# One block for embedding and attention: where the first expert weights are split, and when the first scores begin

## The diff under test

`prepare` and `attend` share one block: an engine that is through with `prepare` goes on into `attend` without the barrier. `prepare` loads and splits `fc2_w` alone; `fc1_w` is loaded behind it (six experts in `prepare`, eight behind the gates, two during attention), and its 32 pieces are split one per tile during attention, the high half on ScalarE and the low half on VectorE. Three small steps of the layer norm go from GpSimd to VectorE, and the second power of the norm goes behind the gathers and diagonals. TensorE's segment sums of a group are issued one step earlier, ahead of the bias sums. The features (scores projected, squared, normed, turned, padded) of tile 0, and those of tile 1 as far as the norm, are made in the last steps of `prepare` (`EARLY = 2`). `vaug` is cleared by GpSimd instead of VectorE. Several buffers of `prepare` lie in the half of `W1` that is filled later.

```diff
-        block = ctx.enter_context(nc.Block())          # one in prepare, one in attend
+            block = att.enter_context(nc.Block())      # one for both
...
+EARLY = 2
...
+    def high(act, h):
+        e, c = h // 2, h % 2
+        wait_loaded(act, e)
+        if h >= 4:
+            act.wait_ge(s.w1_lo, h - 3)
+        act.activation(v["W1"][:, e, 2 * c, :], raw(e, c), ACT.Copy, scale=WS).then_inc(s.w1_hi, 1)
+    def low(dve, h):
+        e, c = h // 2, h % 2
+        r = (slice(0, P), slice(0, HI1))[c]
+        dve.wait_ge(s.w1_hi, h + 1)
+        dve.scalar_tensor_tensor(v["W1"][r, e, 2 * c + 1, :], raw(e, c)[r], WS, v["W1"][r, e, 2 * c, :],
+                                 ALU.mult, ALU.subtract).then_inc(s.w1_lo, 1)
...                                                     # prepare, SyncE
             def load(e, sem):
-                sp.dma_start(raw1(e, 0), v.fc1_w[e][0:P]).then_inc(sem, 16)
-                for part in range(2):
-                    sp.dma_start(raw1(e, 1)[part * HI1:(part + 1) * HI1], v.fc1_w[e][P:D]).then_inc(sem, 16)
                 sp.dma_start(raw2(e), v.fc2_w[e].rearrange("(k p) n -> p k n", p=P)).then_inc(sem, 16)
...
+            for e in range(E - 2):
+                if e == E // 2 - 2:
+                    sp.wait_ge(s.gates_ok, 1)
+                first.loads(sp, e, (first.sems.ld_w1, first.sems.ld_w1b)[e >= E // 2 - 2])
...                                                     # prepare, GpSimd
-                pool.tensor_tensor(r2[:], rs[:], rs[:], ALU.mult).then_inc(s.r2_ok, 1)
-                pool.tensor_tensor(m2[:], r2[:], var, ALU.mult).then_inc(s.m2_ok, 1)
-                pool.tensor_scalar(m2e[:], m2[:], 1e-6, None, ALU.add).then_inc(s.m2e_ok, 1)
+            def second_norm(i):
                 pool.wait_ge(s.m2e_ok, done(i))
+                pool.wait_ge(s.xs_ok, prev(i, G))
                 pool.tensor_tensor(p2[:], m2e[:], v.neghalf[:, 0:G], ALU.pow).then_inc(s.p2_ok, 1)
...
+            for n in range(EARLY):
+                key.norms(pool, n)
...                                                     # prepare, ScalarE
-                first_hi(n - 1)
                 second_scaled(n - 1)
...
+                if n == STEPS - 3:
+                    key.squares(act, 0)
+                if n == STEPS - 1:
+                    key.powers(act, 0)
+                    key.squares(act, 1)
...                                                     # prepare, TensorE
+                if n == STEPS - 3:
+                    key.project(pe, 0)
+                for i in (0, 1) if n == 0 else ():
+                    segments(i)
...
+                if 1 <= n < NG - 1:
+                    segments(n + 1)
                 bias_sums(n)
...
+                if n == STEPS - 1:
+                    key.project(pe, 1)
...                                                     # prepare, VectorE
+                    dve.tensor_tensor(r2[:], rs[:], rs[:], ALU.mult).then_inc(s.r2_ok, 1)
+                    dve.tensor_tensor(m2[:], r2[:], mv[:, :, 1], ALU.mult).then_inc(s.m2_ok, 1)
+                    dve.tensor_scalar(m2e[:], m2[:], 1e-6, None, ALU.add).then_inc(s.m2e_ok, 1)
...
-                first_lo(n - 1)
...
+                if n == STEPS - 3:
+                    key.sums(dve, 0)
+                if n == STEPS - 2:
+                    key.normed(dve, 0)
+                    key.turned(dve, 0, 0)
...
             product_of(0)
+            key.padded(dve, 0, 0)
             phase_of(1)
+            key.sums(dve, 1)
...                                                     # attend, GpSimd
-            pool.memset(fpad[:], 0.0).then_inc(s.a_zero, 1)
+            pool.wait_ge(ready.h, ready.all_h)
+            pool.memset(vaug[:], 0.0).then_inc(s.a_zero, 1)
             pool.memset(state[:], 0.0).then_inc(s.a_zero, 1)
...                                                     # attend, ScalarE, tile(3): behind the square, ahead of op
+                    first.high(act, n)
...                                                     # attend, TensorE
+            pe.wait_ge(ready.params, ready.all_params)
+            pe.wait_ge(ready.centred, E)
+            pe.wait_ge(ready.bias, 1)
...                                                     # attend, VectorE: behind og, ahead of den
+                if tile(3):
+                    first.low(dve, tile(3)[0])
```

More of the change, by code:

```diff
@@ L210, in program @@
             wproj = sbuf(att, "wproj", [HD, 2, 2, D], F16)
+            key = features(nc, sbuf, sems, bank, att, locals())
+            first = first_weights(nc, sems, locals())
+            block = att.enter_context(nc.Block())
             with ExitStack() as emb:
+                pos = sbuf(emb, "pos", [P, NG, D])
+                segw = sbuf(emb, "segw", [NB * NSEG, NB, D])
+                hotT = sbuf(emb, "hotT", [NB * NSEG, NG * P])
+                seg_hot = sbuf(emb, "seg_hot", [P, NG, NB, NSEG])
+                tok_id = sbuf(emb, "tok_id", [P, NG, NB], I32)
                 params = sbuf(emb, "params", [P, NT, 4 * H])
@@ L214, in program @@
                 wreso = sbuf(emb, "wreso", [P, 4 * H])
-                pos = sbuf(emb, "pos", [P, NG, D])
                 temp = sbuf(emb, "temp", [P, 1])
[L217 to L220, removed]
+                ready = prepare(nc, sbuf, sems, prime, bank, locals())
             attend(nc, sbuf, sems, prime, bank, locals())
@@ L236, in halves, with features, project, squares @@
     return w.rearrange("(k d) n -> d k n", k=2)
+EARLY = 2
+def features(nc, sbuf, sems, bank, ctx, v):
+    v = named("Shared", v)
+    NQ, hf = 2 * H, DH // 2
+    QK = bank[0]
+    ssum = sbuf(ctx, "ssum", [P, NQ])
+    ms = sbuf(ctx, "ms", [P, NQ])
+    rn = sbuf(ctx, "rn", [P, NQ])
+    qn = sbuf(ctx, "qn", [P, 2, H, DH])
+    t1 = sbuf(ctx, "t1", [P, 2, H, DH])
+    rot = sbuf(ctx, "rot", [P, NQ, DH])
+    ex = sbuf(ctx, "aex", [P, NQ * DH])
+    sq = sbuf(ctx, "asq", [P, NQ * DH])
+    minus1 = sbuf(ctx, "minus1", [P, 1])
+    fpad = sbuf(ctx, "fpad", [P, 2, NQ, 2 * DH])
+    s = sems("a_pad", "a_qk", "a_sq", "a_sum", "a_ms", "a_rn", "a_qn", "a_t1", "a_t2", "a_rot", "a_exp", "a_fp",
+             "a_supd")
+    def project(pe, n):
+        pe.wait_ge(s.a_qn, done(n) - 1)
+        for j, (a, c) in enumerate(PAIRS):
+            mm = pe.matmul(QK[:, 0:2 * D], v.latT[:, a, bass.ds(n * P, P)], v.wlat[:, c, 0:2 * D],
+                           start=(j == 0), stop=(j == 2))
+        mm.then_inc(s.a_qk, 1)
+    def squares(act, n):
+        act.wait_ge(s.a_qk, done(n))
+        act.wait_ge(s.a_sum, done(n) - 1)
+        act.activation(sq[:], QK[:, 0:2 * D], ACT.Square).then_inc(s.a_sq, 1)
+    def sums(dve, n):
+        dve.wait_ge(s.a_sq, done(n))
+        dve.wait_ge(s.a_ms, done(n) - 1)
+        dve.tensor_reduce(ssum[:], sq[:].rearrange("p (h d) -> p h d", d=DH), AX.X, ALU.add).then_inc(s.a_sum, 1)
+    def norms(pool, n):
+        wait_alone(pool, s.a_sum, done(n))
+        pool.tensor_scalar(ms[:], ssum[:], 1.0 / DH, 1e-6 * WS * WS, ALU.mult, ALU.add).then_inc(s.a_ms, 1)
+        pool.wait_ge(s.a_ms, done(n))
+        pool.wait_ge(s.a_qn, done(n) - 1)
+        pool.tensor_tensor(rn[:], ms[:], v.neghalf[:, 0:NQ], ALU.pow).then_inc(s.a_rn, 1)
+    def normed(dve, n):
+        dve.wait_ge(s.a_rn, done(n))
+        qk = QK[:, 0:2 * D].rearrange("p (h d) -> p h d", d=DH)
+        dve.tensor_tensor(qn[:].rearrange("p a h d -> p (a h) d"), qk,
+                          rn[:].rearrange("p (h u) -> p h u", u=1).broadcast_to([P, NQ, DH]),
+                          ALU.mult).then_inc(s.a_qn, 1)
+    def turned(dve, n, i):
+        dve.wait_ge(s.a_qn, done(n))
+        def table(k):
+            return v.rope[:, k, :, bass.ds(i, 1), :].broadcast_to([P, 2, H, DH])
+        dve.tensor_tensor(t1[:], qn[:], table(0), ALU.mult).then_inc(s.a_t1, 1)
+        dve.tensor_tensor(qn[:], qn[:], table(1), ALU.mult).then_inc(s.a_t2, 1)
+        dve.wait_ge(s.a_t1, done(n))
+        dve.wait_ge(s.a_t2, done(n))
+        a = t1[:].rearrange("p a h d -> p (a h) d")
+        c = qn[:].rearrange("p a h d -> p (a h) d")
+        dve.scalar_tensor_tensor(rot[:, :, 0:hf], a[:, :, 0:hf], 1.0, c[:, :, hf:],
+                                 ALU.add, ALU.add).then_inc(s.a_rot, 1)
+        dve.scalar_tensor_tensor(rot[:, :, hf:], a[:, :, hf:], 1.0, c[:, :, 0:hf],
+                                 ALU.add, ALU.add).then_inc(s.a_rot, 1)
+    def powers(act, n):
+        act.wait_ge(s.a_fp, done(n) - 1)
+        act.wait_ge(s.a_rot, done(n, 2, 1))
+        act.activation(ex[:], rot[:].rearrange("p h d -> p (h d)"), ACT.Exp, bias=minus1[:, 0:1]).then_inc(s.a_exp, 1)
+    def padded(dve, n, slot):
+        dve.wait_ge(s.a_rot, done(n, 2, 1))
+        dve.wait_ge(s.a_exp, done(n))
+        if n >= 2:
+            dve.wait_ge(s.a_supd, done(n) - 2)
+        dve.scalar_tensor_tensor(fpad[:, slot, :, 0:DH], ex[:].rearrange("p (h d) -> p h d", d=DH), 1.0,
```

(190 more changed lines are left out.)

90 lines of the change are left out of this document (24 added, 66 removed).

## The program it belongs to

```python
h = token_table[x] + segm_table[seg] + pos
x = layernorm(h)
xn = rmsnorm(x) * ln_w;  latent = silu(xn @ w_comp)            # 4096 x 128
q, k, v = split(latent @ w_qkv)                                # 12 heads of 16
q_f, k_f = elu(rope(rmsnorm(q))) + 1, elu(rope(rmsnorm(k))) + 1
gate = clip(1.2 * sigmoid(amp * amp * cos(phase - phase) * temperature) - 0.1, 0.05, 0.95)
state = running sum over tokens of k_f v^T * gate, with a decay
x = x + rmsnorm(q_f @ state / den) @ w_proj * silu(latent @ w_outgate)
h = h + x + gated_ffn(rmsnorm(x))
h = h + sum over experts e of c[t, e] * (ln(gelu(xf @ fc1_w[e] + fc1_b[e])) @ fc2_w[e] + fc2_b[e])
```

## The kernel as it stood

| | before |
|---|---|
| time, median of 3 runs | 1018.42 us (1017.43 to 1019.74) |
| the profiled execution's own time | 1016.75 us |
| its span | 1014.8 us |
| busy: PE, DVE, ACT, POOL | 820.1, 741.5, 585.6, 682.9 us |
| mean granted TensorE clock | 0.94 |
| `prepare`: VectorE's last gate instruction ends | 127.15 us |
| `attend`: steady steps | 8.81 us each |
| `attend`: last instruction ends | 437.4 us |

### Profiler output for the unedited kernel

One profiled execution on the slowest core, in us unless ns is written; L12 is line 12 of the kernel. 1 busy time (PEld: TensorE's weight loads), 2 busy tenths in 40 slices (PEclk: granted clock), 3 DMA queues, 4 the chain that ended last, 5 costly groups with the idle time before them and its releaser, 6 DMA issues. The chain is left out here.

```text
span 1014.8 us, 25383 instructions
## 1 busy us (share of the span) xinstructions
PE 820.1 (81%) x7323; PEld 585.3 (58%) x7323; DVE 741.5 (73%) x2381; ACT 585.6 (58%) x1327; POOL 682.9 (67%) x928
## 2 busy tenths in 40 slices
PE   2998448888888988749889883689999999999762
PEld 1565337777777777625655552556666666666541
DVE  4599748888888888635788776677876776777872
ACT  2487724444444444356656643377777777777881
POOL 6688057777777777420477767547788777777795
PEclk9999859999999999959999995799999999999995
DMA  8971000000000000010122325445454555541772
GB/s 149 274 190 32 2 1 2 1 2 2 2 2 1 3 2 2 1 48 22 64 104 89 125 110 150 153 90 107 109 104 113 118 115 115 115 96 41 215 215 69
DMA packets 130969, 80.09 MB, mean 79 GB/s; under 512 B 87386, under 2 KB 124854, under 8 KB 130838
## 3 DMA queue, kind: packets, MB, share of 16 engines
q1 hardware_dynamic: 118490, 51.84, 20.9%
q0 software_dynamic: 11488, 26.56, 9.3%
q10 hardware_dynamic: 860, 0.08, 0.1%
HBM read 26.92 MB, written 32.83 MB: 59 GB/s over the span
## 5 line engine op out<-in xcount | busy, mean ns | idle before, releaser
L2095 PE MATMUL bank<-W,hT 128*128 (+1 forms) x1278 | 134.9, 251 | 27.6 <-ACT hT L2147 11.0
L2095 PEld LDWEIGHTS bank<-W,hT 128*128 128x128 f16 x1278 | 100.1, 99 | 75.4 <-issue 37.4
L2347 DVE BATCH_NORM_STATS2 est<-h 128x6 f32<-128x384 f32 x142 | 79.3, 558 | 79.4 <-ACT h L2139 77.4
L2004 POOL DMA_INDIRECT y_tok<-y,dest_i x110 | 119.6, 1087 | 23.3 <-issue 20.6
L977 POOL TENSOR_TENSOR rn<-ms,neghalf 128x24 f32<-128x24 f32 x32 | 133.4, 4168 | 2.7
L2082 PE MATMUL bank<-W,exT 128*128 (+1 forms) x590 | 120.4, 336 | 7.1 <-issue 4.0
L1315 POOL DMA_INDIRECT x_rows<-xp,slot_i x96 | 96.3, 1003 | 33.9 <-issue 26.4
L2139 ACT ACTIVATE h<-bank 128x384 f32<-128x384 f32 x142 | 69.5, 489 | 48.8 <-PE bank L2082 47.4
L2000 POOL TENSOR_TENSOR ers<-eva,neghalf 128x1 f32<-128x1 f32 x142 | 83.3, 586 | 11.9 <-POOL eva L1992 0.2
L2147 ACT ACTIVATE hT<-bank 128x384 f16<-128x384 f16 x142 | 69.5, 489 | 37.3 <-PE bank L2115 32.4
L1496 PE MATMUL bank<-xnT,w 96*128 96x512 f16 x384 | 87.9, 388 | 2.0 <-ACT xnT L1469 2.0
(11 more groups left out here) (322 smaller groups left out, 1971.4 us busy)
## 6 DMA issues: line engine op xcount, KB each, us to landing
x1buf<-y_tok SPq DMA_DIRECT2D x32, 288.0 KB, 3.8
x_rows<-xp SPq DMA_DIRECT2D x8, 512.0 KB, 2.9
W<-in_L_ffn_fc_w SPq DMA_DIRECT2D x14, 288.0 KB, 6.0
out<-hbuf SPq DMA_DIRECT2D x32, 96.0 KB, 2.2
W<-in_L_ffn_fc_w SPq DMA_DIRECT2D x14, 192.0 KB, 5.3
W<-in_L_ffn_fc_w SPq DMA_DIRECT2D x28, 96.0 KB, 5.5
x_rows<-zero SPq DMA_DIRECT2D x16, 128.0 KB
exT<-x_rows SPq DMA_TRANSPOSE x118
```

The costliest lines, as they stand in the source:

```text
L2004: pool.indirect_dma_start(v.y_tok, bass.IndirectOffsetOnAxis(ap=dest_i[:, k:k + 1], axis=0), y[:, k % 4, :], None).then_inc(e_out[k % 4], 16)
L2095: mm = pe.matmul(YP[m][:, 0:D], hT[:, m, a, c * P:(c + 1) * P], w[:, b, c, :], start=(j == 0 and c == 0), stop=(j == 2 and c == FK - 1))
L2347: dve.bn_stats(st[:, m, :], h[:, m, :]).then_inc(s.e_st, 1)
```

## On the chip

The edit hardly moved the run time (+0.42%).

| | before | after |
|---|---|---|
| time, median of 6 runs each | 1018.78 us (1017.43 to 1019.74) | 1022.58 us (1019.22 to 1024.06) |
| ratio of the times, 95% interval | | 1.0042 [1.0022, 1.0061] |
| span of the profiled execution | 1014.8 us | 1020.5 us |
| busy: PE, DVE, ACT, POOL | 820.1, 741.5, 585.6, 682.9 us | 825.0, 744.2, 590.7, 684.3 us |
| mean granted TensorE clock | 0.94 | 0.933 |

A forecast was written before the change was run, and what follows sets the result against it. It took the first stage as bound by weight waits until about 40 us, then by full VectorE and TensorE. Gains of 12 (start), 3 (later steps), 7 (opening), less 3 (tail) and 1 (attention), gave 18 us: 1000 us, range 988 to 1009.

The forecast's parts named there:

- the first stage's later steps become 3 us shorter over six steps: First stage after its start: TensorE holds the step near 9.5 us against 10.2, VectorE takes small norm steps; 3 us less.
- The start gains 12 us: Start of first stage, waiting for weights until about 40 us: half the weight traffic removed, segment sums freed; 12 us less.
- The tail costs 3 us: End of the first stage: early features and perhaps two more table loads cost about 3 us.
- The opening gains 7 us, not 14: Attention's opening: two tiles' features ready shorten the chain, GpSimd still clears buffers about 4 us; 7 us less.
- The moved weight halves cost about 1 us in attention: Attention's 8.8 us step: moved halves fall into idle places of VectorE and ScalarE; 0 to 0.1 us a step, 1 counted.
- The way named as the strongest to a slower kernel: Attention: VectorE sets the step, 32 times 1.06 us is paid, 34 us against 22 gained: 1030 us; slower 0.06.

## Looking back

### Why the prediction was wrong

The prediction said 1000 us (range 988 to 1009), faster; the kernel took 1022.58 us, 0.4% slower than before. The main cause: TensorE's segment sums, moved ahead of the bias sums, now wait in mid-step for VectorE's sum of that same step, and everything behind them in TensorE's order waits too. With that one order put back the kernel took 1008.5 us, 14 us less, and 0.9% less than before the change.

- **The step that failed: the first stage's later steps become 3 us shorter over six steps.** The prediction took the larger of two busy sums as the step ("TensorE holds the step near 9.5 us against 10.2"). By its own rows TensorE was busy for 39.70 of 41 us, 9.8 us a step and not 9.5. More than that, engines that are each full for 10 us do not make a step of 10 us once one's work stands in the middle of the other's. The four steps from group 3 to group 7 took 51.6 us in place of 40.6: a chain of 11.15 us through VectorE, TensorE, ScalarE and VectorE where the clock was full, and 12.9 to 14.5 us in the three steps in which TensorE's granted clock fell behind a wait of about 2 us and the same bias sums took 3.1 to 4.0 us in place of 2.1. With the order put back they took 39.6 us, so that even then the gain over these four steps is 1.0 us. Of the 12.0 us between the two orders an estimate from these figures puts 5.0 us to the chain (four steps of 11.15 us against 39.6 us) and 7.0 us to the lower clock (what the three slower steps took above 11.15 us each). The page PSUM — Partial Sum Buffer of the Trainium skill (section "Engine vs sequencer instructions") says that matmuls start and complete in program order. The trace agrees: the bias sums, which need nothing of that wait, stood behind the segment sums and their 1.99 us.
- **The start gains 12 us.** It gained 6.3. The wait of 13.38 us for weights was read rightly as a wait, but its end hardly moved: the first bias sums began at 25.00 us in place of 26.61, although half the traffic was gone. The first weight transfer waits for the token gathers in both kernels, and it was issued at 18.11 us in place of 16.04; TensorE stood for VectorE's first sum (7.74 us) and only 1.35 us for weights.
- **The tail costs 3 us.** It cost 5.9. ScalarE's table loads were counted as two, and there were five of 1.28 us: the early exponential stands between Silu, Sin and Tanh. With the exponential moved behind the gates one is left, the tail is 2.4 us shorter, and the opening gives 1.5 us of that back. The other 3.5 us that the tail grew by are not traced to a cause.
- **The opening gains 7 us, not 14.** It gained 10.7, the mechanism as told, with GpSimd's power and clearing as its end. Tail and opening together gained 4.8 us, where 4 were forecast: the two sizes missed in opposite directions, and that the pair came out right is luck.
- **The moved weight halves cost about 1 us in attention.** Right: attention took 291.8 us, against 290.5, and its steady step stayed at 8.8 us. VectorE's 0.63 us of waiting became 0.54 us of work and 0.17 us of waiting. The way named as the strongest to a slower kernel, 34 us paid in attention, did not come.
- **Not counted: 2.7 us between attention's last instruction and the next block** (4.83 us against 2.14). It goes with the one block; sending the bias rows earlier left it at 4.83 us, and its cause was not found.

Without the failed step the direction would have been right: with the segment sums put back, the change is 9.6 us faster than the kernel before, against 18 forecast, and most of the remaining difference is the start.

### What to carry to other kernels

Moving an instruction earlier in an in-order queue moves its wait ahead of everything behind it: before doing so, ask which event releases it, and whether what stands behind feeds that same step's end on the other engine. If it does, two engines that overlapped become one chain, and the step is the sum along the chain and not the larger busy time. And work that fits a wait that the steady timeline shows, as the weight halves did in attention, can be had for almost nothing.

### What the runs showed of the hardware

- TensorE's clock made the chain dearer than its waits: by the estimate above 7.0 of the 12.0 us. In the changed kernel's four steps the granted clock was 0.87 on average, TensorE standing 2.0 to 2.2 us per step for VectorE, and the same 12 matmuls took 2.12 us at the upper level (2.4 GHz) and 4.02 us at the lower (1.2 GHz). The waits alone do not say when it falls: in one of the four steps TensorE stood 1.99 us and the clock stayed at 1.00. With the order put back the profile shows 1.00. It is no sure thing: with the exponential moved and the bias rows sent earlier as well the clock was 0.87 once more from 46 to 86 us, and one of the four steps took 12.2 us. It fell there behind a wait of 1.70 us for VectorE; with the order alone put back the same wait of 1.70 us stands in the same step, and the clock did not fall. The page TensorE: Matmul & The Clock Gate of the Trainium skill (section "HAM oscillation — how this bites in real kernels") describes loops whose idle gaps bring the throttle back again and again; this trace agrees as far as the one lower clock and the longer matmuls go.
- A table load took 1.28 us, and the activation behind it began at once (load at 126.55, exponential at 127.84). The page ScalarE: Activation LUTs of the Trainium skill (section "What ACT_TABLE_LOAD costs") gives about 1283 ns for the load, with which the trace agrees, and about 1380 ns more for a drain, which it does not show. Silu, Tanh and Sin ran without a load between them before the change; one Exp among them brought five, its own included.
